# Spreading half 0's block numbers with PE, another share of the table splits for PE, and zero matmuls among the last layers

## The edit

Half 0's numbers are no longer stored to DRAM and loaded back on all partitions. PE multiplies them by a column of a selection matrix (`row_of`) that is broadcast over 128 output columns, which puts one field's row on every partition of PSUM, and ACT copies it into `wide`, in six copies between its splits. The units with matmuls on PE are now 2, 4 and 6 instead of 0, 2 and 4; for them PE subtracts the high part alone (`left`), ACT copies the middle part, and DVE makes the low part of all ten units, while its subtraction of the high part (`rest`) is left to the seven other units. ACT's three low copies are gone. DVE's one-hots for half 0 come one unit later. The 20 matmuls of zeros at the start are gone; 14 matmuls of zeros, 256 columns each, stand between the last tile's layers of pieces 1 and 2. The last tile's first sum is cut in two (`0:P`, `P:2P`). ACT makes a one-element copy at its start.

```diff
@@ -9,8 +9,9 @@
 SLOTS = 3
 SUM_SLOTS = 2
 
-PE_UNITS = (0, 2, 4)
-WARM = 20
+WARM_END = 14
+
+PE_UNITS = (2, 4, 6)
 
 FIRST_FIELDS = 27
 ROUND = float(3 * 2 ** 22)
...
@@ -145,6 +149,11 @@
         raw = [h1[:, :, :].rearrange("p m n -> p (m n)"), w2_sb[:, :, :].rearrange("p m n -> p (m n)"), prod_flat]
 
 
+        SPREADS = [(range(kinds[LAST].first, LOOKED), 2), (range(0, 2), 0), (range(2, 4), 1), (range(4, 8), 2),
+                   (range(8, 10), 0), (range(10, 11), 1)]
+        assert LOOKED == 15 and kinds[LAST].first == 11
+
+
         tables, units = [], []
         for n, k in enumerate(kinds):
             field = k.outer * k.inner * D
...
@@ -255,6 +267,12 @@
                 return rows_ps[n][:, f * width:(f + 1) * width]
             return late_ps[:, f // (k.fields // 2), f % (k.fields // 2) * width:(f % (k.fields // 2) + 1) * width]
 
+        def spread_ps(i):
+
+            fields, at = SPREADS[i]
+            held = late_ps[:, :, :] if at == 2 else rows_ps[at][:, :].unsqueeze(1)
+            return held if len(fields) > 1 else held[:, :, 0:HALF]
+
         def load_wide(sp, half):
             numbers_by_half = numbers_dram.rearrange("(h f) n -> h (f n)", f=LOOKED)
             sp.dma_start(wide[:, half % 2, :], numbers_by_half[half:half + 1, :].to_broadcast([P, LOOKED * HALF])
@@ -272,22 +290,21 @@
             sp.dma_start(ids_first[:, :], ids[0:P, :]).then_inc(ids_first_loaded, 16)
             sp.dma_start(rows_in, ids_by_half).then_inc(rows_in_loaded, 16)
             sp.dma_start(const[:, :], consts).then_inc(const_loaded, 16)
+            sp.dma_start(ids_all[:, :, :], ids.rearrange("(t p) f -> p t f", p=P)).then_inc(ids_loaded, 16)
             sp.dma_start(ident[:, :], identity).then_inc(ident_loaded, 16)
-            sp.dma_start(ids_all[:, :, :], ids.rearrange("(t p) f -> p t f", p=P)).then_inc(ids_loaded, 16)
             for i, (n, lot) in enumerate(tables):
                 k = kinds[n]
-                if i == KINDS:
-                    sp.wait_ge(numbers_stored, 16)
-                    load_wide(sp, 0)
                 for p in (slice(0, k.rows // 16 * 16), slice(k.rows // 16 * 16, k.rows)):
                     sp.dma_start(raw[n][p, lot], looked_tables[n][p, lot]).then_inc(tables_loaded[i], 16)
 
             sp.wait_ge(tables_loaded[len(tables) - 1], 32)
+            sp.wait_ge(numbers_stored, 16)
             load_wide(sp, 1)
+
+            sp.wait_ge(numbers_spread, len(SPREADS))
             for tile in range(SUM_SLOTS):
                 load_dense(sp, tile)
-            for u in range(KINDS - 1):
-                sp.wait_ge(*low_of(u))
+            sp.wait_ge(low_made, KINDS - 1)
             for tensor, source in ((b1_sb[:, :], b1), (b2_sb[:, :], b2), (w3_sb[:, :], w3),
                                    (w1_sb[:, :, :], w1.rearrange("(c p) n -> p c n", p=P)),
                                    (w2_sb[:, :, :], w2.rearrange("(c p) n -> p c n", p=P))):
...
@@ -419,22 +436,33 @@
                 nc.scalar.copy(part_of(u, 0), upper(unit_of(raw[units[u][1]], u))).then_inc(high_made, 1)
 
             def middle(u):
-                act.wait_ge(rest_made, u + 1)
+                act.wait_ge(*rest_of(u))
                 nc.scalar.copy(part_of(u, 1), upper(split_ps(u))).then_inc(middle_made, 1)
 
-            def low(u):
-                act.wait_ge(left_made, PE_UNITS.index(u) + 1)
-                nc.scalar.copy(part_of(u, 2), split_ps(u)).then_inc(low_copied, 1)
-
+            def copy_numbers(i):
+                fields = SPREADS[i][0]
+                act.wait_ge(numbers_spread, i + 1)
+                source = spread_ps(i)
+                nc.scalar.copy(wide[:, 0, fields[0] * HALF:(fields[-1] + 1) * HALF].rearrange(
+                    "p (b n) -> p b n", b=source.shape[1]), source).then_inc(wide_copied, 1)
+
+
+            act.wait_ge(zeros_made, 1)
+            nc.scalar.copy(hot[0][:, 0, 0, 0:1], zeros[:, 0:1]).then_inc(table_in, 1)
             act.wait_ge(numbers_made, 1)
             act.dma_start(numbers_dram, numbers).then_inc(numbers_stored, 16)
+            for i in range(3):
+                copy_numbers(i)
             for u in range(len(units)):
-                high(u)
+                if u - 1 not in PE_UNITS:
+                    high(u)
+                if u in PE_UNITS:
+                    high(u + 1)
                 middle(u)
-
-                for v in (u - 1, u):
-                    if v in PE_UNITS and (v < u) == (v + 1 < len(units) and units[v + 1][0] == units[v][0]):
-                        low(v)
+                if u < 2:
+                    copy_numbers(3 + u)
+                if u == 2:
+                    copy_numbers(5)
 
 
             ONE = sum(n == LAST for _, n, _ in STEPS)
@@ -524,7 +552,7 @@
                 dve.wait_ge(tables_loaded[units[u][0]], 32)
                 if u >= 2:
 
-                    dve.wait_ge(*low_of(u - 2))
+                    dve.wait_ge(low_made, u - 1)
                 held = unit_of(raw[units[u][1]], u)
                 nc.vector.tensor_tensor(split_ps(u), held, upper(held), ALU.subtract).then_inc(rest_made, 1)
 
@@ -534,17 +562,23 @@
 
             def split_tables():
                 for u in range(len(units)):
-                    rest(u)
-                    if u and u - 1 not in PE_UNITS:
+                    if u not in PE_UNITS:
+                        rest(u)
+                    if u:
                         low(u - 1)
-                    if u == KINDS:
+                    if u == KINDS + 1:
                         first_one_hots(0, [LAST])
-                    if u == KINDS + 2:
+                    if u == KINDS + 3:
                         first_one_hots(0, range(LAST))
                 low(len(units) - 1)
 
             def first_one_hots(half, some):
-                dve.wait_ge(wide_loaded[half], 16)
+                if half:
+                    dve.wait_ge(wide_loaded[half], 16)
+                else:
+                    dve.wait_ge(wide_copied, 1 if some == [LAST] else len(SPREADS))
+
+                    dve.wait_ge(table_in, 1)
                 for n in some:
                     k = kinds[n]
                     for a in range(k.outer):
@@ -654,7 +688,8 @@
                     bass.AP(first_ring.tensor, first_ring.offset + D, ring), ALU.mult).then_inc(multiplied, 1)
                 dve.wait_ge(transposed, tile - SUM_SLOTS + 1)
                 dve.wait_ge(multiplied, before + 1)
-                reduce(tile, 0, 2 * P)
+                reduce(tile, 0, P)
+                reduce(tile, P, 2 * P)
                 reduce(tile, 2 * P, WITHIN)
                 dve.wait_ge(late_ready, 1)
                 shape = [P, LATE_FIELDS, FIRST_FIELDS, D]
@@ -676,6 +711,7 @@
             dve.wait_ge(const_loaded, 16)
             dve.wait_ge(rows_in_loaded, 16)
             number_blocks()
+            nc.vector.tensor_copy(row_of[:, :], const[:, ROW_OF:ROW_OF + LOOKED]).then_inc(row_of_made, 1)
             dve.wait_ge(ident_loaded, 16)
             nc.vector.tensor_scalar(minus[:, :], ident[:, :], -1.0, None, ALU.mult).then_inc(minus_made, 1)
             dve.wait_ge(ids_loaded, 16)
...
@@ -713,34 +749,46 @@
                 if fields[-1] == k.fields - 1:
                     last.then_inc(looked_up[n], 1)
 
-            def warm():
+            def spread_numbers():
+                pe.wait_ge(row_of_made, 1)
+                pe.wait_ge(numbers_made, 1)
+                for i, (fields, at) in enumerate(SPREADS):
+                    if i >= 3:
+
+                        pe.wait_ge(wide_copied, i - 2)
+                    for j, f in enumerate(fields):
+                        last = nc.tensor.matmul(
+                            spread_ps(i)[:, j // 2, j % 2 * HALF:(j % 2 + 1) * HALF],
+                            row_of[0:LOOKED, f:f + 1].to_broadcast([LOOKED, P]), numbers[0:LOOKED, :],
+                            start=True, stop=True)
+                    last.then_inc(numbers_spread, 1)
+
+            def warm(out_ps, times):
 
                 pe.wait_ge(zeros_made, 1)
-                for _ in range(WARM):
-                    nc.tensor.matmul(late_ps[:, 0, :], zeros[:, 0:P], zeros[:, :], start=True, stop=True)
+                for _ in range(times):
+                    nc.tensor.matmul(out_ps, zeros[:, 0:P], zeros[:, :], start=True, stop=True)
 
             def left(u):
 
+                pe.wait_ge(tables_loaded[units[u][0]], 32)
                 pe.wait_ge(high_made, u + 1)
-                pe.wait_ge(middle_made, u + 1)
+
+                pe.wait_ge(low_made, u - 1)
                 n = units[u][1]
                 rows = kinds[n].rows
                 for b in range(2):
                     nc.tensor.matmul(split_ps(u)[:, b, :], ident[0:rows, 0:rows], unit_of(raw[n], u)[:, b, :],
                                      start=True, stop=False)
-                    for part in range(2):
```

(52 more changed lines are left out.)

## What the kernel has to compute

```python
# ids: 2048 x 32; 32 tables of 1000, 1250, 12500 or 125000 rows of 16 floats
e = jnp.stack([tbl_0[ids[:, 0]], ..., tbl_31[ids[:, 31]]], axis=1)   # 2048 x 32 x 16
row, col = all pairs i < j of the 32 fields                          # 496 pairs
z = jnp.sum(e[:, row, :] * e[:, col, :], axis=2)
h = jnp.concatenate([z, dense_ctx], axis=1)                          # 2048 x 512
h = jnp.maximum(h @ W_top1 + b_top1, 0.0)                            # 512 x 512
h = jnp.maximum(h @ W_top2 + b_top2, 0.0)                            # 512 x 256
y = h @ W_top3                                                       # 256 x 1
```

## Baseline

| what | value |
|---|---|
| median of 3 runs | 379.5 us (378.19 to 380.52) |
| the profiled execution | 380.79 us, its span 379.0 us |
| busy share of the span | DVE 93%, PE 82%, ACT 71%, POOL 69% |
| first multiplication of pairs begins (L603) | 47.99 us |
| last sum of pairs ends, first transposes of it begin | 369.09 us, 367.48 us |
| DVE idle before 33.37 us | 2.12 us for `wide`, 4.1 us for ACT's low copy, 3.8 us for a table |

### One profiled run, no edit

How to read it: one execution, slowest core, us unless ns; L and a number is a source line. 1 busy time by engine, 2 the same in 40 slices (tenths; PEclk the granted TensorE clock), 3 DMA queues, 4 the chain that set the end, 5 groups by cost and what they waited for, 6 DMA issues and landing times.

```text
span 379.0 us, 8425 instructions
## 1 busy us (share of the span) xinstructions
PE 309.5 (82%) x3580; PEld 283.8 (75%) x3580; DVE 352.8 (93%) x200; ACT 269.1 (71%) x290; POOL 262.3 (69%) x276
## 2 busy tenths in 40 slices
PE   7358783993699959995999689977989599989746
PEld 2237773993798859894989589967989598967746
DVE  4485999999999999999999999999999999999991
ACT  2644698999989987898969887998897712013311
POOL 5777877777777777777777777777777777775000
PEclk9859997798699969998799969998999699989996
DMA  7969201311311131101301030110100001131000
GB/s 174 272 151 316 76 9 10 110 11 8 112 9 9 7 111 11 10 8 8 112 8 10 7 113 8 10 9 9 9 7 9 9 8 8 10 90 34 3 0 1
DMA packets 18047, 17.94 MB, mean 47 GB/s; under 512 B 9980, under 2 KB 15212, under 8 KB 18010
## 3 DMA queue, kind: packets, MB, share of 16 engines
q1 hardware_dynamic: 9027, 15.09, 13.0%
q0 software_dynamic: 8704, 2.25, 7.6%
q10 hardware_dynamic: 279, 0.07, 0.1%
HBM read 17.31 MB, written 0.07 MB: 46 GB/s over the span
## 4 chain that ended last, share of the span: by engine, by line
DVE 53%; issue 37%; DMA 5%; PE 4%; ACT 1%; DVEq 0%; SPq 0%; ACTq 0%
DVE z L611 35%; DVE emb L578 6%; DVE picked L567 4%; DMA wide<-numbers_dram 3%; DVE prod L606 2%; DVE prod L651 2%; DVE parts L533 1%; DVE hot L551 1%; PE late_ps L708 1%; DMA numbers_dram<-z 1%; DVE emb_ps L529 1%; PE mlp_ps L823 1%; PE rows_ps L782 1%; DVE prod L661 1%; DVE mlp_ps L529 1%
## 5 line engine op out<-in xcount | busy, mean ns | idle before, releaser
L321 POOL DMA_INDIRECT emb<-table,ids_all x255 | 243.7, 956 | 77.7 <-issue 77.7
L708 PE MATMUL late_ps<-parts,hot 125*128 125x160 bf16 x1920 | 142.0, 238 | 14.0 <-DVE parts L533 7.9
L708 PEld LDWEIGHTS late_ps<-parts,hot 125*128 125x128 bf16 x1920 | 138.8, 100 | 15.3 <-ACT hot L340 6.3
L611 DVE TENSOR_REDUCE z<-prod 128x496 f32<-128x7936 f32 (+4 forms) x19 | 134.8, 7103 | 0.1
L603 DVE TENSOR_TENSOR prod<-emb_ps,emb 128x7680 f32<-128x7680 f32 x15 | 122.4, 8158 | 1.6
L332 ACT ACTIVATE hot<-wide,const 125x1024 bf16<-125x1024 f16 (+2 forms) x94 | 111.6, 1225 | 0.0
L340 ACT ACTIVATE hot<-hot,const 125x2048 bf16<-125x2048 bf16 (+2 forms) x59 | 103.8, 1781 | 0.1
L708 PE MATMUL rows_ps<-parts,hot 125*128 125x64 bf16 (+1 forms) x1056 | 47.6, 218 | 20.6 <-DVE picked L567 20.5
L708 PEld LDWEIGHTS rows_ps<-parts,hot 125*128 125x128 bf16 x1056 | 45.9, 113 | 23.0 <-issue 22.7
L800 PE MATMUL mlp_ps<-zT,w_sb 128*128 128x256 f32 (+1 forms) x256 | 55.4, 376 | 1.4 <-ACT zT L384 1.4
L800 PEld LDWEIGHTS mlp_ps<-zT,w_sb 128*128 128x128 f32 x256 | 46.8, 195 | 7.8 <-ACT zT L384 1.8
(11 more groups left out here) (63 smaller groups left out, 150.8 us busy)
## 6 DMA issues: line engine op xcount, KB each, us to landing
wide<-numbers_dram SPq DMA_DIRECT2D x8, 960.0 KB, 4.9
emb<-table,ids_all POOLq DMA_INDIRECT x255, 2.4
prod<-tables SPq DMA_DIRECT2D x4, 700.0 KB
w_sb<-w SPq DMA_DIRECT2D x1, 1024.0 KB
parts<-w_last SPq DMA_DIRECT2D x1, 1024.0 KB, 5.2
w_sb<-w SPq DMA_DIRECT2D x1, 512.0 KB
w_sb<-tables SPq DMA_DIRECT2D x1, 350.0 KB
h<-tables SPq DMA_DIRECT2D x1, 336.0 KB
```

Of the source, the lines that this page charges most:

```text
L321: nc.gpsimd.indirect_dma_start(emb[:, s, f * D:(f + 1) * D], None, gathered_tables[f - LOOKED], bass.IndirectOffsetOnAxis(ap=at, axis=0)). ...
L611: nc.vector.reduce_sum(z[:, tile % SUM_SLOTS, first:end], prod_flat[:, first * D:end * D].rearrange("p (q d) -> p q d", d=D), AX_X).then_i ...
L708: last = nc.tensor.matmul(rows_of(n, f), hot[n][0:k.rows, half % 2, a, f * HALF + i * P:f * HALF + (i + 1) * P], parts[n][0:k.rows, part, ...
```

## A guess before measuring

DVE, nearly gapless from the first multiplication at 47.99 us, was taken to bind, so only the start and the end could pay: 379.5 - 2.7 - 1.5 = 375.3 us, range 372.0 to 378.5.

## On the chip

New time over old: 0.9945, so faster.

The changed kernel takes 376.5 us, median of 20 runs (375.17 to 378.92), and the kernel before 379.23 us, median of 20 runs beside them (375.73 to 380.52). The medians lie 2.7 us apart. The ratio, which is estimated from all runs, is 0.9945, 95% interval 0.9924 to 0.9966, or 2.1 us less. The profiled execution took 377.94 us with a span of 376.1 us (380.79 us and 379.0 us before).

The account below looks back on a forecast made before the run.

Parts of the forecast that it names:

- 2.7 us from the start: Start: DVE's first multiplication of pairs, at 47.99 us before, begins 1 to 5 us earlier, about 2.7 us.
- 1.5 us from the end: Last layers on PE: 2.5 us back if zeros hold the clock, taken as 1.5 us for the chance they don't.
- the likeliest case: Whole kernel: faster by over 1%, chance 0.56; within 1% had 0.38, slower by over 1% 0.06.
- The zeros hold the clock: End: zeros keep PE from half clock, so pieces 2 and 3 and the second layer give back 2.5 us.
- The wait for `wide` goes, and its transfer leaves the tables' path: Start: DVE's 2.12 us wait for `wide` goes, and the 0.96 MB transfer no longer stands among the tables' loads.
- Units 2, 4 and 6 wait for PE: Start: high copy, PE matmuls and middle copy stand in the open before DVE; DVE idles about 4 us again.
- unit 2's matmuls: Start, PE cold at 0.50 of the clock: 3.5 us, between copies of 0.9 us each.
- the last low part: Start, DVE: last low part seen at 37 to 39.5 us, instead of 42.3 us.
- PE's look-ups: Start, PE: four field groups of 2.2 us and one of 2.3 from about 31 us, ending near 43 us, before 44.7.

Follow-up runs that it names:

- the start alone: Changed kernel without the zeros and with the last tile's first sum in one piece, against the kernel before: 377.88 us, ratio 0.9982 (0.9951 to 1.0013).

## Review

### Why the prediction was right or wrong

The forecast was 375.3 us, in a range of 372.0 to 378.5 us, with 2.7 us from the start and 1.5 us from the end. Measured were 376.5 us, inside the range; but the likeliest case was given as faster by over 1% (0.56), and the kernel is faster by 0.55%, within 1%. The forecast gain of 4.2 us was some 1.5 to 2 us too large: the medians lie 2.7 us apart, and the ratio makes 2.1 us.

**Main cause of the measured outcome.** The largest part that the runs show is PE at full clock in the last layers. In the profiles of the whole change the time from the last sum to the end of the span is 7.08 and 7.13 us; in the kernel before it was 9.91 us, with the second layer's 16 matmuls at 3.05 us instead of 2.00 us. With the zeros taken out of the changed kernel the ratio to the kernel before is 0.9999 (0.9964 to 1.0033), with zeros and cut taken out 0.9982 (0.9951 to 1.0013), and with both in it is 0.9945 (0.9924 to 0.9966) and, measured again, 0.995 (0.9922 to 0.9978). So the end accounts for 0.3% to 0.5% (1.2 to 2 us), and the start for 0 to 0.2%, which is not told from zero; the intervals are wide enough to move 0.3% between the two.

**The zeros hold the clock: right, with a size that differs by execution.** It had been taken as 2.5 us if they hold and 1.5 us on the average. Three things were not foreseen. Without zeros the clock is not always down: the changed start with the end of before had an end of 7.15 us in one profile, the whole change without zeros 8.18 us in another. With zeros it is not always up: in one execution the end took 8.44 us, with the last piece's layers still at half speed. And zeros added to the kernel before gave a ratio of 0.9984 (0.9945 to 1.0022): in its profile the clock was down when they came, they took 2.35 us instead of 1.69 us and held up the next transpose, for an end of 8.81 us.

**The terms were read from one long execution of the kernel before.** Its profile took 380.79 us, more than any of its timed runs (375.57 to 380.6 us), and the terms were taken off a median of 379.5 us. Taken off the profile's own time, the same 4.2 us give 376.6 us, next to the 376.5 us measured. That is in part luck: between the profiles the end gave 2.8 us where 1.5 us was put in, and at the last sum the start gave 0.1 to 2.0 us where 2.7 us was put in. The kernel before has no fixed start or end either. The shortest end seen in any profile is 2.8 us below its 9.91 us, but its shortest runs (375.57 to 375.95 us) are 4.8 to 5.2 us below its profile's time, so its time up to the last sum differs by 2 us or more as well. The forecast weighed the chance that PE is at half clock at the end of the changed kernel, and not the chance that it is at full clock at the end of the kernel before. This is worked out from the times; no profile shows the kernel before at such a time.

**The wait for `wide` goes, and its transfer leaves the tables' path: true, but no gain is seen from it.** With half 0's block numbers again stored and loaded by DMA, and all else changed, the ratio was 0.9922 (0.9886 to 0.9958), not above that of the whole change, and the first multiplication came at 44.62 us instead of 45.72 to 47.05 us. The new order of DVE's work puts the one-hots behind unit 3's low part, at 20.95 us there, by when the load is in. Spreading by PE also costs ACT six copies. One of them (1.02 us) stands ahead of the middle copy of unit 1, for which DVE waits 1.44 us with these copies and 0.53 us without them; this wait was not in the sum.

**Units 2, 4 and 6 wait for PE: right mechanism, undersized.** The forecast had one idle time of DVE of about 4 us for a high copy, PE's matmuls at half speed and a middle copy. In the profile of the whole change DVE stood 4.72 us for unit 2 and 1.24 us for unit 6, 5.96 us in sum. The single terms were near: 3.7 us for unit 2's matmuls (3.5 us forecast), the last low part at 40.06 us (37 to 39.5 us), PE's look-ups ended at 44.3 us (43 us). In that profile the first multiplication began 0.94 us earlier than before, in five others with the same code up to there at 45.72 to 46.10 us, which is 1.9 to 2.3 us earlier than the 47.99 us of before, near the 2.7 us forecast. A second profile with the start of before has 48.44 us. That PE's half speed in these units costs time is shown by the changed kernel with zero matmuls ahead of and between them: pairs of identity matmuls took 0.84 us instead of 1.67 us, the first multiplication came at 43.69 us, and the kernel took 375.14 us, ratio 0.9909 (0.988 to 0.9939). The Trainium skill, in "TensorE: Matmul & The Clock Gate", section "What's actually happening", says the low clock is the default and activity lifts it. The traces agree: in this kernel 14 zero matmuls of 256 columns took 3.17 us as PE's first work, and 14 such matmuls among the last layers took 1.69 us.

**The step that was missed: what happens between the start and the last sum.** The forecast let every microsecond of the start reach the end, as DVE has hardly a gap behind it. But in the first profile of the changed kernel tile 2's look-ups wait for ACT's one-hots until 66.0 us, PE stands idle for 7.6 us ahead of them and its clock falls to 0.50. The 120 matmuls take 11.37 us, DVE waits 0.69 us for them, and the multiplications are 21.04 us apart there instead of 20.25 us. With 64 zero matmuls in that idle time the 120 matmuls took 8.47 us and the distance was 20.26 us. This loss differs by execution, too: it was 0.50 to 0.79 us in five profiles of the changed start without zeros at this place, and nought in three others, while the two profiles with the start of before have 0 and 0.24 us.

Behind it stands a second limit, seen with all units taken off PE: the first multiplication came at 41.47 us, but the time was 376.54 us, ratio 0.9933 (0.9908 to 0.9958). POOL issues 17 gathers for each tile at 1.25 us, 21.2 us a tile, and DVE waited 6.1 us over the run for ACT's copies of the gathered rows. A part of this may be that the gathers were late in this execution, by 1.7 to 4.3 us at the last one against ten other profiles, which isn't explained. In a kernel whose first multiplication came at 43.69 us DVE waited for these rows only 0.19 us. In the profiles of the whole change DVE has no wait for gathered rows, so this limit is no cause of its time.

What stays open: how the start's gain divides. At the last sum the five profiles with the changed start as it is are 0.1 to 2.0 us ahead of the profile of before (369.02 to 367.05 us against 369.09 us), while the start alone differs from before by 0 to 0.2% in the times. The spread of the kernel before, as worked out above, may account for that. Which part of the new start brings it forward (the order of DVE's work, its low parts for all ten units) was not tried by itself.

### What to carry to other kernels

A start that runs ahead of a steady stage pays only until the next engine binds: look at every other engine's own stream (here POOL's 21.2 us a tile against DVE's 20.26 us), and at idle times of PE that lower its clock ahead of work that is waited for, before a gain at the start is put down in full. Small matmuls to hold PE's clock are worth most where the critical chain is PE's own, as in the last layers, and less where the clock is already down when they come, since they then run at half speed in front of the work. And where a chain's speed depends on the clock, one profile is one draw: compare the spread of many runs, with and without the part. If terms are read from a profile, take them off that profile's own time, and ask where it lies among the runs: here 1.3 us above the median.

### What the runs showed of the hardware that was not expected

The granted clock is not the whole truth in the start. In the changed kernel, whose first work on PE are the short spreading matmuls, the window from 17 to 20 us shows a granted clock of 1.00, but the pair of identity matmuls took 1.67 us, just what it took at a granted 0.50 in the kernel before, and 0.84 us when zeros kept PE busy. The kernel before shows the same: a granted clock of 1.00 from 0 to 4 us, while its zero matmuls of 512 columns, PE's first work, took up to 0.63 us each, and the fastest of them 0.38 us. The durations, not the column, tell the speed there. The Trainium skill has a caution of this kind in "TensorE: Matmul & The Clock Gate", section "Seeing it yourself": the clock's trace events on trn2 have been seen to be unreliable. This case agrees for the stretch before the first fall.

Equal code gave a first multiplication at 45.72 to 47.05 us, and ends of 7.15 to 8.18 us without the zeros. The runs of one kernel lie up to 4.7 us apart on one chip (375.86 to 380.6 us for the kernel before, 375.99 to 380.55 us for the changed start alone), which is more than these two differences make together.
